# Softmax weights of the last two batches: two float16 halves against one float32 tile

### What is the reference?

```python
x = x + wkv(layernorm(x), ctx)                   # 16 batches, 128 positions, 256 features
x = x + moe_ffn(layernorm(x))                    # 16 experts, top 6, and a shared one
x = x + attention(layernorm(x), ctx, ctx)        # below
x = x + ball_ffn(layernorm(x))                   # x @ W * scale, scaled back by tanh(norm)/norm

def attention(q, k, v):                          # 8 heads; 16 channels (of the 128 positions) a head
    attn = einsum('bct,bcs->bts', qh * scale, kh * scale)     # 256 x 256 for each head
    attn = softmax(attn, axis=-1)
    return einsum('bts,bcs->bct', attn, vh)
```

### What was edited?

For batches 14 and 15 ScalarE writes the exponential into one of four float32 tiles that take turns (the two `pr` and the two `hb`, the latter free once the experts' stage is through), and nothing is split. The values stand in float32 with their column of ones in `v_whole`, a part of `xn`, written by ScalarE. Each step has four float32 products instead of twelve float16 ones, and waits for the exponential itself. VectorE's share of `pr_lo` goes, with `low_parts`, `low_on_vector` and `pr_lo_late`. All other batches are computed as before.

```diff
--- before.py
+++ after.py
@@ -155,18 +155,6 @@
         parts.append(cuts)
         landed.append(16 * had[r % 3])
     return parts, landed
-
-
-def low_parts(k):
-
-
-    first = 8 * FIRST_LAST
-    late = max(0, k - first) // 2
-    return k - late, late
-
-
-def low_on_vector(k):
-    return low_parts(k + 1)[1] > low_parts(k)[1]
 
 
 def bank_uses():
@@ -318,6 +306,10 @@
         mx = [sb(f"mx{i}", [P, HALF, HEADS]) for i in range(2)]
         shift = sb("shift", [HEADS, FEAT], F16)
         pr = [sb(f"pr{i}", [P, 2 * FEAT]) for i in range(2)]
+        whole = [pr[0], pr[1], hb[0], hb[1]]
+        v_size = HALF * HEADS * (CH + 1)
+        v_whole = [xn[:, :, :].rearrange("p b t -> p (b t)")[:, i * v_size:(i + 1) * v_size].rearrange("p (s h c) -> p s h c", s=HALF, h=HEADS)
+                   for i in range(BATCH - FIRST_LAST)]
         pr_hi = [sb(f"pr_hi{i}", [P, 2 * FEAT], F16) for i in range(4)]
         pr_lo = [sb(f"pr_lo{i}", [P, 2 * FEAT], F16) for i in range(3)]
         rsum = sb("rsum", [P, HALF * HEADS])
@@ -395,7 +387,6 @@
         exp_read = sem("exp_read")
         pr_hi_ready = sem("pr_hi_ready")
         pr_lo_ready = sem("pr_lo_ready")
-        pr_lo_late = sem("pr_lo_late")
         v_hi_ready = sem("v_hi_ready")
         att_ready = sem("att_ready")
         up_ready = sem("up_ready")
@@ -418,6 +409,7 @@
         ks_in = [sem(f"ks_in{i}") for i in range(QK)]
         vb_in = [sem(f"vb_in{i}") for i in range(2)]
         v_ready = sem("v_ready")
+        v_whole_ready = sem("v_whole_ready")
         q_out = [sem(f"q_out{i}") for i in range(QK)]
         qz_in = [sem(f"qz_in{i}") for i in range(QK)]
         shift_out = sem("shift_out")
@@ -622,14 +614,14 @@
                 if a == 1:
                     pool.wait_ge(q_ready, m + 1)
                     nc.gpsimd.tensor_tensor(q_parts[:, 1, :], q[:, :], q_parts[:, 0, :], ALU.subtract).then_inc(q_lo_ready, 1)
-                if a == plan["v_split"]:
+                if a == plan["v_split"] and m < FIRST_LAST:
                     pool.wait_ge(v_hi_ready, 2 * (m + 1))
                     for st in range(HALF):
                         ins = nc.gpsimd.tensor_tensor(v_lo[m % 2][:, st, :, 0:CH],
                                                       vb[m % 2][:, st, :].rearrange("p (h c) -> p h c", h=HEADS),
                                                       v_hi[m % 2][:, st, :, 0:CH], ALU.subtract)
                     ins.then_inc(v_ready, 1)
-                if a - 1 in plan["exps"] and not low_on_vector(8 * m + plan["exps"].index(a - 1)):
+                if a - 1 in plan["exps"] and m < FIRST_LAST:
                     e = plan["exps"].index(a - 1)
                     pool.wait_ge(pr_hi_ready, 8 * m + e + 1)
                     if 8 * m + e >= 3:
@@ -741,17 +733,36 @@
                     e = plan["exps"].index(a)
                     no = score_no[("exp", m, e)]
                     act.wait_ge(score_written, no)
+                    if m >= FIRST_LAST:
+                        late = 8 * (m - FIRST_LAST) + e
+                        if late >= 4:
+                            act.wait_ge(av_done, 8 * m + e - 3)
+                        elif late >= 2:
+                            act.wait_ge(h_lo_ready, TILES * BLOCKS)
+                        else:
+                            act.wait_ge(pr_lo_ready, 8 * m + e - 1)
+                        nc.scalar.activation(whole[late % 4][:, :], score_ps[score_bank[("exp", m, e)]][:, :], ACT.Exp,
+                                             scale=1.0 / CH).then_inc(exp_read, 1)
+                if a in plan["exps"] and m < FIRST_LAST:
                     if 8 * m + e >= 2:
-                        act.wait_ge(pr_lo_ready, low_parts(8 * m + e - 1)[0])
-                        if low_parts(8 * m + e - 1)[1]:
-                            act.wait_ge(pr_lo_late, low_parts(8 * m + e - 1)[1])
+                        act.wait_ge(pr_lo_ready, 8 * m + e - 1)
                     nc.scalar.activation(pr[e % 2][:, :], score_ps[score_bank[("exp", m, e)]][:, :], ACT.Exp,
                                          scale=1.0 / CH).then_inc(exp_read, 1)
                     act.wait_ge(exp_read, 8 * m + e + 1)
                     if 8 * m + e >= 4:
                         act.wait_ge(av_done, 8 * m + e - 3)
                     nc.scalar.activation(pr_hi[e % 4][:, :], pr[e % 2][:, :], ACT.Copy).then_inc(pr_hi_ready, 1)
-                if a == plan["v_split"]:
+                if a == plan["v_split"] and m >= FIRST_LAST:
+                    act.wait_ge(vb_in[m % 2], 16 * (m // 2 + 1))
+                    act.wait_ge(consts_set, N_SET)
+                    act.wait_ge(misc_written, misc_no[("x2", BLOCKS - 1, 1)])
+                    nc.scalar.activation(v_whole[m - FIRST_LAST][:, :, :, CH:CH + 1],
+                                         neg_half[:, 0:1].unsqueeze(2).unsqueeze(3).to_broadcast([P, HALF, HEADS, 1]),
+                                         ACT.Copy, scale=-2.0).then_inc(v_whole_ready, 1)
+                    for st in range(HALF):
+                        nc.scalar.activation(v_whole[m - FIRST_LAST][:, st, :, 0:CH], vb[m % 2][:, st, :].rearrange("p (h c) -> p h c", h=HEADS),
+                                             ACT.Copy).then_inc(v_whole_ready, 1)
+                if a == plan["v_split"] and m < FIRST_LAST:
                     act.wait_ge(vb_in[m % 2], 16 * (m // 2 + 1))
                     if m >= 2:
                         act.wait_ge(av_done, 8 * (m - 1))
@@ -908,12 +919,6 @@
                     dst = mx[m % 2][:, tt, :].rearrange("q (a p) -> q a p", a=2)[:, :, p]
                     nc.vector.tensor_reduce(dst, score_ps[score_bank[("max", m, v)]][:, :].rearrange("q (a k) -> q a k", a=2), AX_X,
                                             ALU.max).then_inc(max_read, 1)
-                if a - 1 in plan["exps"] and low_on_vector(8 * m + plan["exps"].index(a - 1)):
-                    e = plan["exps"].index(a - 1)
-                    dve.wait_ge(pr_hi_ready, 8 * m + e + 1)
-                    dve.wait_ge(av_done, 8 * m + e - 2)
-                    nc.vector.tensor_tensor(pr_lo[(8 * m + e) % 3][:, :], pr[e % 2][:, :], pr_hi[e % 4][:, :],
-                                            ALU.subtract).then_inc(pr_lo_late, 1)
                 if a == plan["values_out"]:
 
                     dve.wait_ge(av_done, 8 * (m + 1))
@@ -1203,12 +1208,24 @@
                     e = plan["values"].index(a)
                     p, st = e // 2, e % 2
                     if e == 0:
-                        pe.wait_ge(v_ready, m + 1)
+                        if m < FIRST_LAST:
+                            pe.wait_ge(v_ready, m + 1)
+                        else:
+                            pe.wait_ge(v_whole_ready, (HALF + 1) * (m - FIRST_LAST + 1))
                         if m >= 1:
                             pe.wait_ge(att_ready, m)
-                    pe.wait_ge(pr_lo_ready, low_parts(8 * m + e + 1)[0])
-                    if low_parts(8 * m + e + 1)[1]:
-                        pe.wait_ge(pr_lo_late, low_parts(8 * m + e + 1)[1])
+                if a in plan["values"] and m >= FIRST_LAST:
+                    pe.wait_ge(exp_read, 8 * m + e + 1)
+                    for half in range(2):
+                        h = p + PAIRS * half
+                        for tt in range(HALF):
+                            cols = slice(half * FEAT + tt * P, half * FEAT + (tt + 1) * P)
+                            ins = nc.tensor.matmul(av[:, tt * HEADS + h, :], whole[(8 * (m - FIRST_LAST) + e) % 4][:, cols],
+                                                   v_whole[m - FIRST_LAST][:, st, h, :], start=(e == 0 and half == 0 and tt == 0),
+                                                   stop=(e == 7), skip_group_check=True)
+                    ins.then_inc(av_done, 1)
+                if a in plan["values"] and m < FIRST_LAST:
+                    pe.wait_ge(pr_lo_ready, 8 * m + e + 1)
                     for half in range(2):
                         h = p + PAIRS * half
                         for tt in range(HALF):
```

### What does the profiler show before the change?

How to read it: one execution, slowest core, us unless ns; L and a number is a source line. 1 busy time by engine, 2 the same in 40 slices (tenths; PEclk the granted TensorE clock), 3 DMA queues, 4 the chain that set the end, 5 groups by cost and what they waited for, 6 DMA issues and landing times.

```text
span 705.0 us, 14532 instructions
## 1 busy us (share of the span) xinstructions
PE 584.5 (83%) x4988; PEld 381.8 (54%) x4988; DVE 531.7 (75%) x1218; ACT 398.9 (57%) x794; POOL 432.4 (61%) x461
## 2 busy tenths in 40 slices
PE   0176677999899999988999999899998889876774
PEld 0044456555456665645666656556666657653342
DVE  6774896768997587899968767898597766774644
ACT  3657466354456534446666575555674756657481
POOL 3657698446676434769565575675565657758341
PEclk9999689999999999999999999999999989995555
DMA  7454221342212314231312132314112222221000
GB/s 213 132 167 143 76 65 52 95 123 66 76 31 74 102 39 116 85 105 42 103 58 72 50 105 75 99 39 114 53 47 59 74 78 82 72 63 57 28 9 15
DMA packets 61433, 55.56 MB, mean 79 GB/s; under 512 B 8544, under 2 KB 49536, under 8 KB 61360
## 3 DMA queue, kind: packets, MB, share of 16 engines
q1 hardware_dynamic: 61360, 54.64, 26.5%
HBM read 48.12 MB, written 6.49 MB: 77 GB/s over the span
## 4 chain that ended last, share of the span: by engine, by line
PE 39%; DVE 24%; issue 13%; POOL 9%; ACT 8%; DMA 4%; SPq 2%; POOLq 0%; ACTq 0%; DVEq 0%
PE gate_ps L1124 11%; PE up_ps L1124 8%; POOL pr_lo L637 4%; DVE mx L909 4%; PE y_ps L1145 3%; PE y_ps L1147 3%; PE y_ps L1146 3%; DVE gate_ps L861 3%; PE av_ps L1220 2%; PE score_ps L1199 2%; DVE th L868 2%; PE score_ps L1184 2%; ACT pr L748 2%; PE misc_ps L1239 2%; ACT xn L784 2%
## 5 line engine op out<-in xcount | busy, mean ns | idle before, releaser
L602 POOL TENSOR_TENSOR h_lo<-hb,h_hi 128x512 f16<-128x512 f32 (+1 forms) x125 | 125.7, 1006 | 98.2 <-ACT h_hi L710 98.2
L637 POOL TENSOR_TENSOR pr_lo<-pr,pr_hi 128x512 f16<-128x512 f32 x120 | 139.1, 1164 | 34.5 <-ACT pr_hi L753 34.5
L702 ACT ACTIVATE th<-gate_ps 128x512 f32<-128x512 f32 (+1 forms) x125 | 63.4, 507 | 153.1 <-PE gate_ps L1124 124.8
L1145 PE MATMUL y_ps<-w_hi,h_hi 128*128 128x256 f16 x400 | 110.8, 277 | 3.6 <-POOL h_lo L602 3.6
L1147 PE MATMUL y_ps<-w_hi,h_lo 128*128 128x256 f16 x400 | 110.8, 277 | 0.0
L1146 PE MATMUL y_ps<-w_lo,h_hi 128*128 128x256 f16 x400 | 110.8, 277 | 0.0
L1124 PE MATMUL gate_ps<-xT_hi,w_hi 128*128 128x512 f16 (+1 forms) x250 | 86.6, 346 | 24.5 <-DVE th L868 21.7
L909 DVE TENSOR_REDUCE mx<-score_ps 128x2 f32<-128x512 f32 x112 | 76.6, 686 | 28.1 <-PE score_ps L1184 27.5
L861 DVE SCALAR_TENSOR_TENSOR gate_ps<-th,gate_ps 128x512 f32<-128x512 f32 (+1 forms) x110 | 63.8, 580 | 42.4 <-ACT th L702 42.0
L1124 PE MATMUL up_ps<-xT_hi,w_hi 128*128 128x512 f16 (+1 forms) x250 | 86.8, 347 | 5.0 <-DVE hb L880 4.6
L748 ACT ACTIVATE pr<-score_ps 128x512 f32<-128x512 f32 x128 | 75.2, 587 | 24.1 <-PE score_ps L1199 21.2
(11 more groups left out here) (174 smaller groups left out, 1308.8 us busy)
## 6 DMA issues: line engine op xcount, KB each, us to landing
cb<-c_scratch SPq DMA_DIRECT2D x24, 256.0 KB, 3.5
qz<-experts SPq DMA_DIRECT2D x13, 384.0 KB, 3.5
arena<-experts SPq DMA_DIRECT2D x12, 384.0 KB, 4.0
cb<-c_scratch SPq DMA_DIRECT2D x28, 128.0 KB, 3.2
ks<-k_scratch SPq DMA_DIRECT2D x96, 32.0 KB, 1.8
qz<-q_scratch SPq DMA_DIRECT2D x96, 32.0 KB, 1.9
cb<-c_scratch SPq DMA_DIRECT2D x12, 224.0 KB, 3.1
cb<-c_scratch SPq DMA_DIRECT2D x12, 192.0 KB, 2.7
```

Of the source, the lines that this page charges most:

```text
L602: nc.gpsimd.tensor_tensor(h_lo[t % (LAG + 1)][:, 0:tok], hb[t % 2][:, 0:tok], h_hi[t % (LAG + 1)][:, 0:tok], ALU.subtract).then_inc(h_lo_r ...
L637: nc.gpsimd.tensor_tensor(pr_lo[(8 * m + e) % 3][:, :], pr[e % 2][:, :], pr_hi[e % 4][:, :], ALU.subtract).then_inc(pr_lo_ready, 1)
L1145: nc.tensor.matmul(dst, rows_hi, w_hi[:, 2, j, :], start=(j == 0 and b % 2 == 0), stop=False, skip_group_check=True)
```

### How fast was the old version?

| | us |
|---|---|
| time before, median of 3 | 702.23 (701.45 to 704.35) |
| the profiled execution's own time | 706.79 |
| its span, first to last instruction | 705.0 |
| TensorE busy | 584.5 (83%) |
| VectorE busy | 531.7 (75%) |
| GpSimd busy | 432.4 (61%) |
| ScalarE busy | 398.9 (57%) |

### Did it help?

The kernel now needs 1.6% more time.

| | us |
|---|---|
| time before, beside it | 701.84 (700.99 to 704.35) |
| time after, median of 4 | 714.65 (713.6 to 715.12) |
| ratio | 1.0165, 95% interval 1.0141 to 1.0189: slower, by less than 2% |
| the profiled execution's own time; its span | 714.37; 712.6 |

The medians differ by 12.8 us and the two spans by 7.6 us only, since the profiled execution of before was a late one: it took 706.79 us, more than any of the timed ones, and it reached batch 14's first score at 663.40 us, the one of after at 659.43 us. Up to there both run the same work. From there to the end it is 41.6 us before (705.0 - 663.40) and 53.2 us after (712.6 - 659.43): 11.6 us more.

A forecast was written before the change was run, and what follows sets the result against it. The prediction took TensorE's float32 products to become the bound in batches 14 and 15; at the low clock +6 us from each gave +12, 714 us. With the full-clock case (698 us) weighed, it predicted 713 us, range 698 to 720.

The forecast's parts named there:

- The bound moves from the ScalarE and GpSimd loop to TensorE: Batches 14 and 15: copy and remainder leave the loop of about 1.29 us a step, and TensorE's float32 products become the bound.
- A step costs 2.1 to 2.4 us: Step of the last two batches: eight float32 instructions, 1.6 to 2.0 us, plus the 512-column score make 2.1 to 2.4.
- The price of an instruction: Each of the two instructions of a float32 product was put at 0.20 to 0.25 us at the low clock.
- Batch 15 takes 18 us for 12: Batch 15 at the low clock: its eight steps take 18 us instead of 12, +6.
- Batch 14's products cost 12 us more, and 6 of them are hidden by TensorE's idle time and by a few us at the full clock: Batch 14: products cost 8 x 1.5 = 12 us more, about 6 hidden by idle time and full clock, so +6.
- the 12 of the sum: Whole kernel at the low clock: +6 from batch 15 and +6 from batch 14, together +12, giving 714 us.
- The other side: a packed TensorE gets the full clock and the time is 698 us: Last two batches at 2.4 GHz: 0.11 us an instruction, 1.1 to 1.2 a step, 698 us; chance one in four.

### Why was the prediction right, and which of its terms were off?

**The main cause.** The four float32 products of a step are eight instructions with 128 weight columns each, of 0.19 to 0.21 us, together 1.5 to 1.7 us of TensorE at the 1.2 GHz clock, where twelve float16 products took 0.32 us. That outweighs what leaving out the copy and the remainder gives. With the same structure but float16 products, the low parts left out, the kernel took 696.5 us (ratio 0.9913 to the kernel before), with float32 ones 714.65 us (1.0165): the one gains 6 us, float32 in its place costs 18, and the sum is the measured 12 to 13. In batch 15, where both profiles have the low clock, that is 17.3 us against 6.3. With half of the weight columns in the float32 products, the same number of instructions and the same 17 streamed columns it took 705.3 us, and an instruction 0.108 us in place of 0.205.

**The bound moves from the ScalarE and GpSimd loop to TensorE.** This step held. The chain that ended last ran through exponential, copy and remainder before, and runs through score 0.43 us and products 1.52 us after; GpSimd has nothing between 660 and 675 us, and ScalarE's exponentials wait for scores for 15.0 us between 660 and 700 us, where they waited 0.7 us before.

**A step costs 2.1 to 2.4 us.** Too much: it is 1.95 us, 0.43 for the score and 1.52 for the products (1.66 in the last four, which have no score between them). The price of an instruction, estimated at 0.20 to 0.25 us from the loads of the float32 ffn product (1.36 us for four, less their latency), was 0.19 to 0.21: the low end and just below it.

**Batch 15 takes 18 us for 12.** It takes 17.3 for 12.1, +5.2 for a forecast of +6. The size is near in part by luck: the 18 us were eight steps that were forecast too dear, and what the sum left out made up for it. In the chain the products take 12.7 us, the four scores among them 1.7, two transposes of batch 14's result 0.5, and 2.4 us go by before the first product, with the first scores and the first exponential; that start stands in no term of the forecast. With the change in batch 15 alone the kernel took 707.4 us beside 702.3.

**Batch 14's products cost 12 us more, and 6 of them are hidden by TensorE's idle time and by a few us at the full clock.** The +6 was too small, as this stretch grew by 7.3 us, and both of its parts were too large. The products take 12.5 us in the chain of the change where eight times 0.32 us stood, 10.0 us more; so 2.7 us are hidden, which is just what TensorE's records left open in this stretch before. No time at the full clock helped in the profiled execution: it has 0.50 all through, where the one of before had some 3.4 us at full; no trace shows the clock of the other executions there. The two terms missed in opposite directions, +7.3 and +5.2 for +6 and +6, and the end after the last product became 0.9 us shorter, for which the sum had no term. That the total, 11.6 us in the profiles and 12.8 in the medians, lies so near the 12 of the sum is in part luck.

**The other side: a packed TensorE gets the full clock and the time is 698 us.** It did not happen. TensorE's records fill 38.8 of 40 us between 660 and 700 us, and the granted clock is 0.50 throughout. The Trainium skill, TensorE: Matmul & The Clock Gate, section "The HAM clock gate", has sustained matmul activity release the throttle; by that rule this stretch would have come to 2.4 GHz, and the trace does not agree. But the price named for that case was nearly right: in a run with extra wide matmuls beside the products the clock was full for 3.5 us, and eight instructions took 0.81 us there (0.10 each for 0.11), which with a score at that clock (about 0.22 us) makes a step of about 1.0 us for the 1.1 to 1.2 forecast, under the 1.29 us of the loop before. The slowdown is thus one of float32 products at the low clock; how this kernel would end with the full clock held was not measured.

### What carries over to other kernels?

Here a float32 product with 17 streamed columns cost what its 128 weight columns cost, 0.2 us for each of its two instructions, where a float16 product of the same shape is one instruction of 0.03 us. Three float16 products in place of one float32 product were thus far cheaper (0.08 against 0.4 us at the low clock), although they are more of them. Splitting costs other engines time; price both sides per step, at the clock that the stretch is granted, before taking the split away. Taking the copy and the remainder away, with four float16 products a step in place of twelve, was worth 6 us by itself; that gain is there where the result can do without the low parts.

### What did the runs show of the hardware that was not expected?

- The granted clock stayed at 0.50 for 40 us in which TensorE's records fill nearly all the time (38.8 of 40). In the run with extra wide matmuls it fell from full to 0.50 at about 669.95 us, after three steps of float32 products and two transposes and ahead of the first extra matmul, with no gap in TensorE's records, and stayed there up to 706 us.
- Two executions with the same instructions had different clocks: up to the first extra matmul that run and the changed kernel are the same, and the one had the full clock from 666.5 us on, the other none in that part.
- The price of the float32 products follows the clock: the eight instructions of a step took 0.81 us at the full clock and 1.5 to 1.6 us at the half.
- The last part begins at different times in executions of the same code: batch 14's first score came at 659.4 to 663.4 us in the profiles of before, of the change and of the runs with float16, with batch 15 alone, with half of the columns and with wide matmuls, all of which run the same instructions up to there. A span of one profile is not compared with that of another without such a mark.
